# Set-up products in another order, and dummy TensorE products ahead of two stages, in a fused audio-tower kernel

**Profiler page.** How to read it: one execution, slowest core, us unless ns; L and a number is a source line. 1 busy time by engine, 2 the same in 40 slices (tenths; PEclk the granted TensorE clock), 3 DMA queues, 4 the chain that set the end, 5 groups by cost and what they waited for, 6 DMA issues and landing times.

```text
span 1198.7 us, 22785 instructions
## 1 busy us (share of the span) xinstructions
PE 1140.9 (95%) x6538; PEld 981.1 (82%) x6539; DVE 577.0 (48%) x1453; ACT 374.1 (31%) x940; POOL 393.0 (33%) x533
## 2 busy tenths in 40 slices
PE   8999999999999999994799999999999999999985
PEld 7768888888888888873688888888878888888864
DVE  0356666666666666669533333333333333333322
ACT  2234444444444444442421212212211221221211
POOL 1133333333333333331323433433343343433421
PEclk9999999999999999997899999999999999999988
DMA  9315555555555555558794334333783333333493
GB/s 336 150 45 197 196 193 190 187 187 194 194 191 192 187 184 184 183 180 284 248 332 70 65 58 70 61 62 70 236 248 58 70 59 64 70 54 68 99 348 62
DMA packets 71175, 183.54 MB, mean 153 GB/s; under 512 B 7668, under 2 KB 28660, under 8 KB 66934
## 3 DMA queue, kind: packets, MB, share of 16 engines
q1 hardware_dynamic: 55286, 146.08, 35.2%
q0 software_dynamic: 15872, 37.24, 16.9%
HBM read 101.48 MB, written 81.79 MB: 153 GB/s over the span
## 4 chain that ended last, share of the span: by engine, by line
PE 86%; DMA 5%; SPq 4%; DVE 3%; issue 1%; POOL 0%; ACT 0%; DVEq 0%; POOLq 0%; ACTq 0%
PE bank L1098 16%; PE bank L1099 15%; PE bank L1102 15%; PE bank L1116 11%; PE bank L1120 5%; DMA ring<-expert_parts 4%; PE bank L1108 3%; PE bank L1065 3%; SPq L370 3%; PE bank L1262 2%; PE bank L1121 2%; PE bank L1117 2%; PE bank L1151 2%; PE bank L1196 2%; PE bank L1145 2%
## 5 line engine op out<-in xcount | busy, mean ns | idle before, releaser
L1098 PE MATMUL bank<-ring,xnT_hl 128*128 x560 | 212.5, 379 | 8.0 <-DMA ring<-expert_parts 6.5
L1099 PE MATMUL bank<-ring,xnT_hl 128*128 x560 | 204.8, 366 | 0.0
L539 POOL DMA_INDIRECT rows_out<-acc,s_idx x70 | 112.3, 1604 | 207.0 <-DVE acc L1005 207.0
L474 POOL TENSOR_TENSOR blk_hl<-cutting,blk_hl 128x1408 fp32r<-128x1408 f32 x32 | 103.0, 3220 | 207.1 <-ACT blk_hl L634 207.1
L692 ACT ACTIVATE hT_hl<-bank 128x512 fp32r<-128x512 f32 x70 | 42.0, 600 | 350.9 <-PE bank L1109 350.9
L1102 PE MATMUL bank<-ring,xnT_hl 128*128 x560 | 136.4, 366 | 0.0
L1014 DVE TENSOR_TENSOR hT_hl<-bank,hT_hl 128x512 fp32r<-128x512 f32 x70 | 48.4, 691 | 177.7 <-ACT hT_hl L692 177.7
L1098 PEld LDWEIGHTS bank<-ring,xnT_hl 128*128 128x128 f32 x560 | 106.5, 190 | 19.6 <-issue 10.6
L1116 PE MATMUL bank<-ring,hT_hl 128*128 x420 | 115.1, 409 | 2.8 <-DMA ring<-expert_parts 1.5
L1099 PEld LDWEIGHTS bank<-ring,xnT_hl 128*128 128x128 f32 x560 | 106.5, 190 | 8.6
L1102 PEld LDWEIGHTS bank<-ring,xnT_hl 128*128 128x128 f32 x560 | 106.3, 190 | 7.2
(11 more groups left out here) (242 smaller groups left out, 2178.2 us busy)
## 6 DMA issues: line engine op xcount, KB each, us to landing
expert_parts<-blk_hl SPq DMA_DIRECT2D x32, 1408.0 KB, 5.8
ring<-expert_parts SPq DMA_DIRECT2D x64, 448.0 KB, 8.1
cutting<-in_wpack SPq DMA_DIRECT2D x32, 704.0 KB, 7.5
ring<-expert_parts SPq DMA_DIRECT2D x24, 512.0 KB, 11.1
xn_rows<-xn SPq DMA_DIRECT2D x32, 256.0 KB, 5.2
rows_out<-acc SPq DMA_DIRECT2D x32, 256.0 KB, 4.4
fold<-in_WqT SPq DMA_DIRECT2D x3, 1024.0 KB, 8.6
fold<-in_WkT SPq DMA_DIRECT2D x3, 1024.0 KB, 15.7
```

Of the source, the lines that this page charges most:

```text
L474: nc.gpsimd.tensor_tensor(blk_hl[:, 1, :], blk_raw, part(blk_hl, 0), ALU.subtract).then_inc(c_lo, 1)
L539: pool.indirect_dma_start(out=out[:, :], out_offset=bass.IndirectOffsetOnAxis(ap=s_idx[:, 0:1], axis=0), in_=y_sb[:], in_offset=None, comp ...
L1098: MM(dst, x[0], w[0], start=start and n == 0, stop=False)
L1099: MM(dst, x[0], w[1], start=False, stop=False)
```

**Starting point.**

| what | value |
|---|---|
| time, median of 3 (lowest to highest) | 1200.81 us (1199.87 to 1200.99) |
| the profiled execution: its time, its span | 1200.56 us, 1198.7 us |
| TensorE busy (matmul) | 1140.9 us, 95% of the span |
| VectorE, ScalarE, GpSimd busy | 48%, 31%, 33% |
| chain that ended last, by engine | TensorE 86%, DMA 5%, SyncE's queue 4%, VectorE 3% |
| set-up, gap between the stages | about 0 to 77 us, about 537 to 599 us |

**Computes.**

```python
h = patches(x) @ W.T + b                                  # 64 x 63 tokens of 512
a = layernorm(h)
Q, K, V = (einsum('bne,hde->hbnd', a, w) for w in (Wq, Wk, Wv))       # 3 heads
w = softmax(einsum('hbnd,hbmd->hbnm', Q, K) / sqrt(512), axis=2)      # over n, the query's axis
h = h + mean(einsum('hbnm,hbmd->hbnd', w, V), axis=0) @ fc_w.T + fc_b
n = layernorm(h).reshape(T, 512)
p = softmax(n @ gate_w); sel = top_k(p + expert_bias, 2)
shared = silu(n @ sw1) * (n @ sw3) @ sw2
routed = for each chosen expert e: g = n * p[e]; silu(g @ w1[e]) * (g @ w3[e]) @ w2[e]
out = h + shared + scatter_add(routed)
```

**Modification.** On TensorE, six dummy products of `ones` with `ones` into an unused bank are put ahead of the mean product, before the wait for the token weights. The products after `qkvA` are put in another order: G of head 0, the fold into `bank[3]`, G of head 1, the first patches, F of head 0, G of head 2, the broadcast. ScalarE's copies follow that order, and VectorE waits for the folded rows (`s_folded`) before the first use of `g00_bc`. Behind the wait for the finished slot list, 36 dummy transposes are put ahead of the first transposes of gathered rows.

```diff
@@ -21,6 +21,7 @@
 PAD_SEQ = 64
 DIM, HEADS, HID, EXPERTS, TOPK = 512, 3, 448, 8, 2
 P, LOG_P = 128, 7
+WARM_START, WARM_ROUTED = 6, 36
 TOKENS = BATCH * PAD_SEQ
 TILES = TOKENS // P
 KT = DIM // P
@@ -569,12 +570,15 @@
                 act_e.wait_ge(s_wa, n + 1)
                 A(qkvA[:, n // KT, n % KT, :], bank[n % 8][:, 0:A1], ACT.Copy).then_inc(s_wae, 1)
 
-            for h in range(HEADS):
+            def G_out(h):
                 act_e.wait_ge(s_gf, h + 1)
                 A(GT[:, h, :], bank[h][:, 0:P], ACT.Copy)
                 A(g_row[:, h:h + 1], bank[h][:, P:A1], ACT.Copy)
                 A(g_col[:, h:h + 1], bank[h][:, 256:257], ACT.Copy)
                 A(g00[0:1, h:h + 1], bank[h][0:1, 320:321], ACT.Copy).then_inc(s_gfe, 1)
+
+            G_out(0)
+            G_out(1)
 
             def F_hi(h):
                 act_e.wait_ge(s_F, h + 1)
@@ -587,9 +591,10 @@
                 A(PT[:], bank[0][:, 0:P], ACT.Copy)
                 A(PT_hl[:, 0, :], bank[0][:, 0:P], ACT.Copy).then_inc(T["t_ptsb"], 1)
 
+            patches_out(0)
+            G_out(2)
             act_e.wait_ge(s_f128, 1)
             A(g00_bc[:], bank[4][:, 0:HEADS], ACT.Copy)
-            patches_out(0)
             A(tail_raw[0:HEADS, :], bank[3][0:HEADS, :], ACT.Copy, scale=1.0 / HEADS).then_inc(s_folded, 1)
             act_e.wait_ge(s_folded, 1)
             act_e.wait_ge(s_const, 1)
@@ -814,6 +819,8 @@
                 if attend:
                     dve.wait_ge(T["t_patch"], a + 1)
                     dve.wait_ge(T["t_sps"], a + 1)
+                    if not ffn:
+                        dve.wait_ge(s_folded, 1)
                     V.tensor_tensor(c_sb[:], bank[0][:, P + A1:P + A1 + HEADS], g00_bc[:], ALU.add).then_inc(T["t_csb"], 1)
                     step("t_var", a, V.tensor_tensor_reduce(out=dots[:], in0=bank[0][:, P:P + A1], in1=patches[:],
                                                             scale=1.0, scalar=0.0, op0=ALU.mult, op1=ALU.add,
@@ -1043,8 +1050,10 @@
             MM = nc.tensor.matmul
 
 
+            pe.wait_ge(s_ones, 1)
+            for n in range(WARM_START):
+                MM(bank[7][:, 0:P], ones[:], ones[:], start=True, stop=True)
             pe.wait_ge(s_tok, 32)
-            pe.wait_ge(s_ones, 1)
             for k in range(KT):
                 ins = MM(bank[0][:, 0:A1], ones[:], A_T[:, k, :], start=k == 0, stop=k == KT - 1)
             ins.then_inc(s_mean, 1)
@@ -1067,7 +1076,7 @@
                 ins.then_inc(s_wa, 1)
             pe.wait_ge(s_wae, 3 * HEADS * KT)
             pe.wait_ge(s_fc, 16)
-            for h in range(HEADS):
+            def product_G(h):
                 QA, KA = qkvA[:, h], qkvA[:, HEADS + h]
                 for dst, lhs, rhs in ((bank[h][:, 0:A1], KA[:, :, 0:P], QA[:, :, :]),
                                       (bank[h][:, 256:257], QA[:, :, 0:P], KA[:, :, P:A1]),
@@ -1082,13 +1091,6 @@
                     ins = MM(bank[5 + h][:], qkvA[:, 2 * HEADS + h, k, 0:P], fcT_sb[:, k, :],
                              start=k == 0, stop=k == KT - 1)
                 ins.then_inc(s_F, 1)
-            for k in range(KT):
-                MM(bank[3][0:HEADS, :], qkvA[:, 2 * HEADS:3 * HEADS, k, P], fcT_sb[:, k, :],
-                   start=k == 0, stop=k == KT - 1)
-            pe.wait_ge(s_gfe, HEADS)
-            pe.wait_ge(s_const, 1)
-            MM(bank[4][:, 0:HEADS], ones_row[0:1, :], g00[0:1, :], start=True, stop=True).then_inc(s_f128, 1)
-
             def products(dst, pairs, lo_ready, start=True, stop=True, steps={}):
 
 
@@ -1219,8 +1221,19 @@
                     down_products(bank[6], hT_hl, lambda k, m: sw2_hl[m][:, k, :],
                                   lambda: pe.wait_ge(T["t_hlo"], f + 1)).then_inc(T["t_ops"], 1)
 
+            product_G(0)
+            for k in range(KT):
+                MM(bank[3][0:HEADS, :], qkvA[:, 2 * HEADS:3 * HEADS, k, P], fcT_sb[:, k, :],
+                   start=k == 0, stop=k == KT - 1)
+            product_G(1)
+            pe.wait_ge(s_gfe, 1)
+            pe.wait_ge(s_const, 1)
             transpose_patches(0)
             product_F(0)
+            product_G(2)
+            pe.wait_ge(s_gfe, HEADS)
+            MM(bank[4][:, 0:HEADS], ones_row[0:1, :], g00[0:1, :], start=True, stop=True).then_inc(s_f128, 1)
+
             token_tile(-1, True, False)
             token_tile(0, True, True)
             with pe.Fori(1, TILES - 2) as i:
@@ -1252,6 +1265,8 @@
                 list_group(G - 1, b, False, b == LB - 1)
             nc.tensor.transpose(bank[3][:, 0:P], ident[:], ident[:]).then_inc(r_list, 1)
             pe.wait_ge(r_done, 1)
+            for n in range(WARM_ROUTED):
+                nc.tensor.transpose(bank[7][:, 0:P], ident[:], ident[:])
 
 
             def transpose_rows(t, c):
```

**After the run.** About level: a run takes 0.27% less time than it did.

The kernel after takes 1196.99 us (median of 20; before in the same measurement 1200.9 us), ratio 0.9973 with a 95% interval of 0.9961 to 0.9984: 3.9 us less by the medians, 3.2 us by the ratio. The profiled execution took 1196.94 us with a span of 1195.2 us; TensorE is busy for 1142.8 us (96%). So the forecast of 1197.1 us was met. Whether its steps were right is another matter.

A forecast was written before the change was run, and what follows sets the result against it. TensorE was taken to bound the kernel where the change acts. The terms 2.0 + 1.7 - 1.3 + 1.3 summed to 3.7 us gained, giving 1197.1 us, range 1194.3 to 1199.6.

The forecast's parts named there:

- The start: Start of the set-up, 8 to 16 us: dummy products ahead of the first product move the clock's rise forward, gaining 2.0 us.
- The fold: First fold, 52 to 58 us: with wide products between the G products the granted clock does not fall, 1.7 us back.
- a later release: Set-up: folded rows released behind the last G product and the broadcast, 13 small stores following; 1.3 us lost.
- The gap between the stages: TensorE's idle 4.43 us before the first gathered transposes: 36 dummies end 1.2 us late, later work gains; net 1.3 us.
- The strongest way to a slower time: Between the stages: the 36 transposes do not raise the clock and end 5.6 us late; time 1206 us.

**Why the time came out as forecast, and which steps were wrong.**

The main cause of the 3.9 us by the medians (ratio 0.9973, 3.2 us) is the six dummy products ahead of the first product. Alone they gave a ratio of 0.9981 (0.9962 to 1.0001); the changed kernel without them fell back to 0.9994 (0.9985 to 1.0002); and with them, the gap's dummies and the old order it was 0.9971 (0.9958 to 0.9984). They do not shorten every execution. In two of four traces with them TensorE's clock rose before the mean product, whose passes then took 1.21 and 1.25 us instead of 2.09, and the first G product started at 41.8 and 41.9 us; in the other two the passes took 2.09 us and it started at 47.0 us, where the four kernels without them have 45.8 to 47.9 us. That about half of all executions go the good way is an inference from the single times: 27 of 55 executions with these dummies ended below 1198 us, and 1 of 111 without them.

*The start, forecast at 2.0 us.* Right as a mean, and that is partly luck. I gave one size for every execution, from the missing passes between 8 and 16 us. By the four traces with the dummies it is a lead of about 4 to 6 us at the first G product or nothing, or a little loss; the changed kernel with and without them, 0.9994 - 0.9973 = 0.0021, gives 2.5 us as a mean. In the two good traces 2.4 us of the lead is there when the first of the nine-matrix products starts (9.0 and 9.1 us instead of 11.4 us), a part of it from products ahead of 8 us, which I had not counted. What decides between the two kinds is not shown: the dummies took the same 2.93 us in both, and no run has more of them, so whether a longer start would lift every execution is open. The Trainium skill, "TensorE: Matmul & The Clock Gate", Part 1, says that the number of matmuls ahead of the first rise differs from run to run of one kernel; the traces agree, with a mean product of 1.21 us in one and 2.09 us in another behind the same six dummies.

*The fold, forecast at 1.7 us gained and 1.3 us lost by a later release.* Near in its two sizes: with the old order, the way from the first G product to the small transfers took 17.31 us with the fall of the clock and 15.61 us in an execution without it, so the fall cost 1.70 us; the new order, without a fall there, took 16.49 us, so the later release costs 0.88 us. What failed is the step from "the clock does not fall at the fold" to "1.7 us come back". The fall comes later instead: in all four traces of the new order the granted clock fell somewhere between 58 and 86 us (in the changed kernel it was 0.55 from 74 to 80 us, behind a wait of 2.56 us for the second patches). The one old-order trace without a fall at the fold had its fall at the second patches too, and each of the eight traces has at least one between 46 and 86 us; what sets its place is not shown. From the first G product to the end of the slot list the four traces in the old order took 536.8 to 537.2 us and the four in the new order 537.5 to 539.6 us. By the times the order is worth nothing that can be told: alone 0.9992 (0.9982 to 1.0003), and taken out of the changed kernel 0.9971 against 0.9973. The forecast of +0.4 us net for it should have been about zero or a small loss.

*The gap between the stages, forecast at 1.3 us.* The size lies within what was measured, and the mechanism was wrong. I had the 36 transposes start at the lower level, raise the clock half way, and end 1.2 us late. The working does not hold either: at its own two paces, 10 us and 5 us for all 36, a rise behind half of them makes 7.5 us in an idle time of 4.43 us, which is 3.1 us late, and the term would have been a loss of about 0.6 us. In fact the clock is still at the upper level when the slot list is done: in the kernel before the record grants 1.00 up to 588 us and 0.51 from 588 to 592 us, behind the idle 4.43 us. The dummies fill that idle time in 4.15 us, delay nothing, and keep the clock up, so both up-products take their four last passes in 0.96 us. From the slot list to the second tile four traces with them took 13.8 to 14.0 us, against 16.0 to 16.3 us without: 2.2 us. In a fifth it was 15.5 us, since the clock fell behind the dummies. By the times it is less sure: the dummies alone gave a ratio of 0.9983 (0.9972 to 0.9995), 2.0 us, but medians only 0.9 us apart. The ratio of the new order and these dummies together is 0.9994 (0.9985 to 1.0002), which does not add up with 0.9983 and the order's 0.9992. The means of all single times do add up: against the kernel before, the start's dummies alone take off 2.3 us, the gap's alone 1.3 us and the order alone nothing; order and gap together 0.9 us, all three 3.3 us. With a standard error of 0.5 to 1.0 us on each, these times cannot tell 1 us for the gap from 2 us.

*The strongest way to a slower time, that the transposes do not raise the clock and end 5.6 us late,* was not put to the test: in all five traces with them the clock was at the upper level when they began.

So the total came out right because each term lay near what was measured as a mean: 2.0 us for the start against about 2.5, 0.4 us for the order against nothing, 1.3 us for the gap against 1 to 2. The gap's term fits by luck: it was a gain of 2.5 us less a late end of 1.2 us; the late end did not come, and the gain was 2.2 us in four traces of five and less by the times.

**What to carry to other kernels.**

In these runs dummy products paid where they moved the clock's first rise ahead of real work, and they shortened the way over a wait that had let the clock fall, where they ended before the data landed. Twenty of them ahead of the second patches ran longer than the wait: that work started 1.2 us later, and no gain could be told. Before counting a removed fall of the clock as a gain, look at the rest of the same stretch: here the fall only moved, in every trace of the new order. Where the clock's rise differs from execution to execution, one profile shows one draw; set the single times of several kernels with and without the part side by side, and cut every trace at the same events. Before pricing dummies in a wait, read the clock just ahead of it and not only behind it: here it was still up and had only to be held.

**What the runs showed of the hardware.**

- Thirty-six f32 transposes of 128x128 took 4.15 us in each of five traces, 0.115 us each, at a granted clock of 1.00. The Trainium skill, "TensorE: Matmul & The Clock Gate", Part 4, says that the upper level does not engage for work in transpose mode; these traces disagree as far as its pace goes, since the four transposes behind them took 0.65 to 0.66 us where the lower level gave 1.11 us. The clock was up before the transposes began, so whether they alone would raise it no run here shows.
- The record of the granted clock says 1.00 up to 28 us in every trace, also where the passes show the lower level: 27 passes from 12 to 16 us before, 39 after, both at 1.00. At the start of a trace the durations tell the level, not the record.
- TensorE could start on the second patches 3.7 to 3.8 us after their issue in five traces and 4.9 us in the profiled execution of the changed kernel, where its wait grew to 2.56 us and the clock fell behind it. It also fell behind waits of 1.13 and 1.33 us in two other kernels, and not behind 1.05 to 1.22 us in three. In two traces of the new order it fell between 60 and 66 us, where no wait was longer than 0.51 us. So the length of the last wait alone does not decide whether the clock falls.
